# An LSTM with a residual, solved by sweeps: x's second block loaded, turned and copied later, with products of zeros between

### What does this kernel compute?

```python
# x: (8, 512, 256), h0 = cond: (8, 256), Wx and Wh: (256, 1024), b: (1024,)
xW = einsum('ntd,dg->ntg', x, Wx) + b
def step((prev_h, prev_c), xw_t):
    a = xw_t + prev_h @ Wh
    i, f, o = sigmoid(a[:, :256]), sigmoid(a[:, 256:512]), sigmoid(a[:, 512:768])
    g = tanh(a[:, 768:])
    next_c = f * prev_c + i * g
    next_h = o * tanh(next_c)
out = x + hs            # hs: h of all 512 steps
```

### What was edited?

ScalarE's queue loads x's second block behind Wx's I and F columns. TensorE turns that block only behind the products of units (0,0) and (0,1), with 2 and 4 products of zeros around the transposes, and clears the bank of unit (1,1) one unit later. ScalarE copies the block (x_high, xT) behind the first cell tanh and writes the bias of G and O of unit (1,1) one turn later. VectorE makes x_low of the second block in turn 4 and one quarter of wx_low in its former place. In the sweeps TensorE no longer waits a second time for gates that it has waited for in the same window. Two products of zeros behind unit (1,0) are gone with their wait.

```diff
--- before.py
+++ after.py
@@ -52,8 +52,7 @@
 
 ORDER = [G, O, I, F]
 
-BUSY = [3, 3, 1]
-FILL = [0, 0, 1, 0]
+BUSY = [3, 4, 2, 2, 4]
 BANK_ENDS = (O, F)
 
 LOW_FROM = 4
@@ -273,10 +272,6 @@
 
 
 
-    def pe_zeros(target, w=W):
-
-        nc.tensor.matmul(target, zeros[:, 0:P], zeros[:, 0:w], start=False, stop=True, skip_group_check=True)
-
     def pe_clear_z(pe, b, c, done, halves=(0, 1)):
         for half in halves:
             mm = nc.tensor.matmul(bank(b, c, half), nothing[:, 0:P], nothing[:, :], start=True, stop=True,
@@ -349,7 +344,7 @@
                 pe.wait_ge(wh_round_made[k], 1)
             pe.wait_ge(main.delta_made[b][k], m + 1)
             for target in range(C):
-                if k == 0:
+                if k == 0 and m not in list(REST) + LOW_FIRST + LOW_SECOND:
 
                     pe.wait_ge(main.gate_done[b][target], gates_by(m + 1))
                 pe_products(b, target, w, k, sent(m, k, before(b)), main.z_ready[b][target] if k == C - 1 else None)
@@ -786,9 +781,9 @@
         def _(act):
             act.dma_start(b_rows[0:GATES * C, :], b_in_dram.rearrange("(r n) -> r n", n=P)).then_inc(b_in, 16)
             act.dma_start(b_rows[GATES * C:, :], h0.rearrange("(r n) -> r n", n=P)).then_inc(b_in, 16)
-            load_x(act, 1)
             for k in range(KD):
                 load_wx(act, IF, k)
+            load_x(act, 1)
 
             nc.scalar.activation(spare[:, :], nc.const_aps.tensor(0.0, [P, 1], F32), ACT.Sigmoid)
             act_x_high(act, 0)
@@ -799,8 +794,6 @@
 
             act.wait_ge(z_started[1][1], 1)
             act_start_z(act, *UNITS[-1], [F], False)
-            act_x_high(act, 1)
-            act_xT(act, 1)
 
             turns = [(m, b, c) for m in range(SWEEPS) for b, c in UNITS]
             for now, following in zip([None] + turns, turns + [None]):
@@ -817,6 +810,8 @@
                 if now:
                     m, b, c = now
                     act_tanh_cell(act, main, m, b, c, m < CHEAP, m >= BY_TANH)
+                if now == turns[0]:
+                    act_x_high(act, 1)
                 if following and following[0] < CHEAP:
                     act_out_gate(act, *following[1:])
                 if following and following[0] >= BY_TANH:
@@ -824,7 +819,9 @@
                 for k in range(C):
                     if now and now[0] == LOW_FIRST[k] and now[2] == 0:
                         act_low_H(act, now[1], k)
-                if following == turns[1]:
+                if now == turns[0]:
+                    act_xT(act, 1)
+                if now == turns[1]:
                     act_start_z(act, *UNITS[-1], [G, O])
                 if following == turns[-1]:
                     act_wh_squares(act, 3)
@@ -862,7 +859,7 @@
                 for k in range(KD):
                     dve_wx_high(dve, half, k)
             dve_x_low(dve, 0)
-            dve_x_low(dve, 1)
+            dve_wx_low(dve, OG, 0)
 
 
             def product(*unit):
@@ -904,7 +901,9 @@
                     dve_delta(dve, *last)
                 if following:
                     dve_product(dve, main, *following, following[0] < CHEAP, following[0] >= BY_TANH)
-                if now in turns[4:12:2]:
+                if now == turns[4]:
+                    dve_x_low(dve, 1)
+                if now in turns[6:12:2]:
                     dve_wx_low(dve, OG if m == 1 else IF, b)
                 if now == turns[12]:
                     for k in range(C):
@@ -980,15 +979,17 @@
             pe.wait_ge(x_high_made, 1)
             pe.wait_ge(xT_copied, 1)
             pe_keep_busy(XT_BANK, BUSY[1])
-            pe_transpose_x(pe, 1)
-            pe.wait_ge(z_started[0][0], GATES)
-            pe_keep_busy(bank(0, 0, OG), BUSY[2])
+            pe.wait_ge(z_started[1][0], GATES)
+            pe_keep_busy(bank(1, 0, OG), BUSY[2])
             for b, c in UNITS:
                 if (b, c) == UNITS[2]:
+                    pe_keep_busy(bank(1, 0, OG), BUSY[3])
+                    pe_transpose_x(pe, 1)
+                    pe_keep_busy(bank(1, 0, OG), BUSY[4])
                     pe.wait_ge(x_high_made, BLOCKS)
+                if (b, c) == UNITS[3]:
                     pe.wait_ge(xT_copied, BLOCKS)
                     pe_clear_z(pe, *UNITS[-1], z_cleared, [1])
-                pe.wait_ge(x_high_made, b + 1)
                 pe.wait_ge(z_started[b][c], GATES)
                 for g in ORDER:
                     if g in (G, I):
@@ -998,10 +999,6 @@
                                               start=False, stop=True, skip_group_check=True)
                     if g in BANK_ENDS:
                         mm.then_inc(main.z_ready[b][c], 1)
-
-                for _ in range(FILL[UNITS.index((b, c))]):
-                    pe.wait_ge(main.gate_done[0][0], gates_by(1))
-                    pe_zeros(z_of(0, 0, G))
 
             pe.wait_ge(starts_made, 5)
             for m in range(SWEEPS - 1):
```

### What does the profiler show before the change?

The page is one execution under the profiler, slowest core; times in us unless marked ns, Lnnn a source line. Parts: engine busy times, 40 slices in busy tenths (PEclk is TensorE's granted clock), DMA queues, the critical chain, the costliest instruction groups (busy, mean ns, idle before and its releaser), DMA issues.

```text
span 106.7 us, 2026 instructions; the slowest of 8 cores (105.9 to 106.7 us)
## 1 busy us (share of the span) xinstructions
PE 85.2 (80%) x669; PEld 61.1 (57%) x669; DVE 98.3 (92%) x247; ACT 90.5 (85%) x228; POOL 4.2 (4%) x30
## 2 busy tenths in 40 slices
PE   5996874888988898888878898869677986759980
PEld 2533553655766576655766677646555773536670
DVE  0399989999999999999999999999999999998991
ACT  0597996988988798888999888999899999999770
POOL 7350000000000000000000000000000000000000
PEclk9999999999999999999999999999999999999998
DMA  3993900000000000000000000000000000000033
GB/s 66 251 256 64 313 34 0 3 9 0 0 0 0 0 6 0 0 0 0 0 6 0 3 0 0 0 0 6 3 0 0 0 0 0 0 6 0 0 99 101
DMA packets 1742, 3.27 MB, mean 31 GB/s; under 512 B 186, under 2 KB 708, under 8 KB 1732
## 3 DMA queue, kind: packets, MB, share of 16 engines
q1 hardware_dynamic: 1280, 2.36, 7.2%
q10 hardware_dynamic: 452, 0.79, 3.2%
HBM read 2.63 MB, written 0.52 MB: 30 GB/s over the span
## 4 chain that ended last, share of the span: by engine, by line
DVE 51%; ACT 15%; DMA 12%; issue 11%; PE 9%; SPq 1%; DVEq 0%
DVE cell L530 20%; DVE product L518 8%; DVE H_int L542 7%; DMA wx<-Wx 6%; DMA wh<-Wh 5%; DVE H L546 4%; ACT gates L438 3%; PE Z L363 3%; ACT gates L435 3%; ACT tanh_cell L459 3%; DVE delta L571 2%; PE Z L307 2%; DVE delta L558 2%; ACT gates L444 2%; ACT forget L454 1%
## 5 line engine op out<-in xcount | busy, mean ns | idle before, releaser
L307 PE MATMUL Z<-delta,wh_round 128*128 128x256 f16 x352 | 46.3, 274 | 13.2 <-DVE delta L571 4.1
L307 PEld LDWEIGHTS Z<-delta,wh_round 128*128 128x128 f16 x352 | 31.4, 98 | 26.5 <-DVE delta L558 8.1
L435 ACT ACTIVATE gates<-Z 128x256 f32<-128x256 f32 (+1 forms) x52 | 19.9, 382 | 1.4 <-PE Z L307 1.1
L530 DVE TENSOR_TENSOR_SCAN cell<-gates,cell,product 128x256 f32<-128x256 f16 (+1 forms) x20 | 14.9, 746 | 0.1
L441 ACT ACTIVATE gates<-Z 128x512 f16<-128x512 f32 x24 | 14.4, 600 | 0.6 <-PE Z L997 0.6
L459 ACT ACTIVATE tanh<-cell 128x256 f16<-128x256 f32 x24 | 10.0, 418 | 5.5 <-DVE cell L530 4.4
L530 DVE TENSOR_TENSOR_SCAN cell<-gates,product 128x256 f32<-128x256 f16 (+1 forms) x20 | 13.7, 684 | 0.1
L518 DVE TENSOR_TENSOR product<-gates 128x256 f16<-128x256 f16 (+1 forms) x40 | 13.5, 338 | 0.2
L459 ACT ACTIVATE tanh_cell<-cell 128x256 f32<-128x256 f32 x28 | 11.7, 419 | 1.5 <-DVE cell L530 1.2
L444 ACT ACTIVATE gates<-Z 128x768 f32<-128x768 f32 x16 | 13.0, 812 | 0.0
L542 DVE SCALAR_TENSOR_TENSOR H_int<-gates,tanh 128x256 int16<-128x256 f16 x24 | 9.8, 410 | 0.0
(11 more groups left out here) (100 smaller groups left out, 125.4 us busy)
## 6 DMA issues: line engine op xcount, KB each, us to landing
wh<-Wh SPq DMA_DIRECT2D x2, 512.0 KB, 5.4
wx<-Wx SPq DMA_DIRECT2D x2, 256.0 KB, 5.0
wx<-Wx ACTq DMA_DIRECT2D x2, 256.0 KB, 6.8
x_rows<-x SPq DMA_DIRECT2D x1, 256.0 KB, 2.9
x_rows<-x ACTq DMA_DIRECT2D x1, 256.0 KB, 4.8
out<-y_rows SPq DMA_DIRECT2D x1, 256.0 KB, 3.1
out<-y_rows SPq DMA_DIRECT2D x2, 128.0 KB, 1.9
b_rows<-b ACTq DMA_DIRECT2D x1, 4.0 KB
```

What stands on the lines that cost most here:

```text
L307: mm = nc.tensor.matmul(z_of(b, target, g), gate_w(w, k, g, target), moved, start=False, stop=True, skip_group_check=True)
L435: nc.scalar.activation(gate_of(tiles, b, c, G), z_of(b, c, G), ACT.Tanh, scale=DOWN).then_inc(s.gate_done[b][c], 1)
L530: nc.vector.tensor_tensor_scan(out=cell[c][:, t], data0=kept, data1=(product_16 if cheap else product)[c][:, t], initial=start, op0=ALU.mu ...
```

### How long did it take before?

| | |
|---|---|
| time, median of 3 runs | 109.03 us (108.97 to 109.08) |
| the profiled execution's own time | 108.52 us |
| its span, slowest core (all cores) | 106.7 us (105.9 to 106.7) |
| granted TensorE clock, both dies | 1.000 and 0.997 |
| busy share: VectorE, ScalarE, TensorE | 92%, 85%, 80% |
| VectorE's waits for transfers up to 22 us: Wx, Wh | 0.22 us, 0.29 us |

### What was predicted before the run?

VectorE, 92% busy behind about 19 us, keeps any start-up loss to the end. Unit (1,1)'s product 0.87 us late, next sweep's gates about 1.1 us late, 0.22 us gained at the first gates: taken as +1.0 us, 110.1 us (109.4 to 110.8).

### Did it help?

Run time went up by 1.1%.

The changed kernel took 110.83 us in the median of six executions (109.3 to 111.1), the kernel before 109.06 us beside it. The ratio is 1.0114, with a 95% interval of 1.0076 to 1.0152: 1.1% slower. 109.03 x 1.0114 is 110.27 us. The profiled execution took 109.3 us, its span was 107.5 us.

What follows compares the result with a forecast made beforehand.

Steps and rivals of the forecast that it cites:

- one chain on three engines: Start-up, unit (1,1): ScalarE's later bias terms delay TensorE's products, then the sigmoid gates, and VectorE's product by 0.87 us.
- The gain: Start-up: Wx's second half no longer behind x's second block; VectorE's 0.22 us wait goes, first gates at most that much earlier.
- ScalarE's gates of the second sweep: Behind unit (1,1): TensorE meets sixteen recurrent products, some 2.1 us, after its products, so these gates come about 1.1 us late.
- the moved x_low and wx_low and the waits that TensorE drops: VectorE's moved pieces are equal in size and TensorE's dropped waits had been met.
- a slack of 0.97 us: Gap between unit (1,1)'s gates and VectorE's product absorbs the move, Wx and Wh waits go: 108.6 us; chance of faster 0.10.
- TensorE bounds nothing by itself: Whole kernel: TensorE, working in order, only passes on what it waits for; no size given.

### Why the prediction of a slower kernel was right

The forecast was 110.1 us (109.4 to 110.8), 1.0 us slower, from one chain on three engines. By the ratio it is 110.27 us; the plain median of the six executions, 110.83 us, stands at the upper end of that range.

The main cause of the loss is that chain. Unit (1,1) is the last of a sweep's four turns, the second half of the hidden units in the second block of time. ScalarE's bias terms of this unit, which TensorE's products of the unit wait for, were moved behind another turn while two copies of x went in ahead of them. On the slowest core they end at 15.91 us instead of 13.64, and VectorE, which carries the rest of the kernel without pauses, waits 1.1 us for the unit's gates. With only these bias terms left out and all else of the change in place, VectorE's product moved from 17.54 to 16.38 us, the wait was gone, and the ratio was 1.0001 (0.9968 to 1.0035) instead of 1.0114 (1.0076 to 1.0152). Point by point:

- **The gain was forecast as 0.22 us**, VectorE's wait for Wx's last part. It was 0.25 us at the first product (11.13 to 10.88 us). It didn't reach the time: the changed kernel was run with six products of zeros in TensorE's new pause, and once more with x's second block loaded ahead again besides. The load order moved the median core's span by 0.45 us (107.85 for 107.4 us) and left the time the same (109.97 for 110.00 us), as the slowest of the eight cores is late either way (median 108.15 and 108.2 us).
- **The chain was forecast step by step**: the out gate ahead of the bias terms ends at 15.08 us, the bias terms at 15.95, TensorE's products at 16.98, the sigmoid gates at 17.60, and VectorE's product of the gates starts 0.87 us late. On the slowest core it measured 15.15, 15.91, 17.01, 17.65 us, and VectorE's product 17.68 for 16.73, 0.95 us late.
- **ScalarE's gates of the second sweep were forecast 1.1 us late.** They start 0.72 us late (18.15 for 17.43 us), and VectorE's first product of that sweep 0.92 us (19.25 for 18.33 us): the term was too large. In the 81 us behind, VectorE was as busy as before (79.93 for 79.96 us), and the spans differ by 0.8 us. That agrees with the forecast that the moved x_low and wx_low and the waits that TensorE drops change nothing; no run tested them by themselves.
- **That a slack of 0.97 us would absorb the move** was named as the way to a faster kernel: VectorE took unit (1,1)'s gates that long after their end. On the fastest core this slack was only 0.58 us (15.38 to 15.96). A good part of either move is absorbed by itself, and not of both. The best core's product of unit (1,1) starts at 15.96 us in the kernel before, at 16.36 with the copies of x late and the bias terms left out, at 16.35 with the bias terms late alone and TensorE's pause filled, and at 17.54 with both. The best spans go the same way: 105.9, 106.3, 106.2 and 107.3 us. Two delays of 0.4 us each made 1.6 us together. With the bias terms late VectorE already waits 0.31 us for the unit's gates, so the slack is used up, and the copies of x, which put the bias terms off from 13.69 to 14.90 us, pass on their 1.2 us whole.
- **"TensorE bounds nothing by itself" was the step that missed.** The change leaves a pause of 1.8 to 2.0 us ahead of unit (1,1)'s products, while ScalarE writes the bias. In five of nine executions one or two cores had a mean granted clock of 0.98 and spans 1.5 us or more longer than their neighbours' 107.4 us, and those executions took 110.7 to 110.9 us, the others 109.3 to 110.2. On such a core of a further execution, one of 111.47 us, the eight products behind the pause took 1.77 instead of 1.05 us. With six products of zeros in the pause no core of 96 was under 0.995, and the time was 110.00 us, ratio 1.0090 (1.0061 to 1.0119). So most of the loss is the chain, and a smaller part the clock, whose size stays open: 0.26 us by the ratios, whose intervals overlap, and up to 0.7 us by the medians. The forecast's total came near without the clock because the chain alone is worth what was forecast (109.03 x 1.0090 is 110.01 us) and the ratio shows little of the rest. That this unforeseen part came out small was luck.

The Trainium skill, in "TensorE: Matmul & The Clock Gate", section "What's actually happening", says that "the default state is throttled, and activity releases the throttle", with 1.2 and 2.4 GHz as the two levels. The traces here agree: behind pauses of TensorE of 2.03 and 2.21 us, in the changed kernel and in the kernel before with its bias terms late, the granted clock of a stretch of 2 us was 0.50, and on three cores the eight products took 1.67 to 1.87 us for 1.03 to 1.05. The section "HAM oscillation — how this bites in real kernels" of the same page tells of products that come behind a wait and start cold; on these three cores too it was the first products behind the wait, those that VectorE waited for. On two others the clock fell only behind them, and it depended on the core and the execution whether it fell at all.

### What carries over to other kernels?

Where engines hand one another the work in turns, ask of each operation that is moved who waits for its result, and add up all that now stands ahead of it on its own engine: two moves of which the slack absorbs a good part singly (0.4 us left of each here) can outrun it together (1.6 us). The cost is read from the one wait that is new on the engine without pauses (here 1.1 us of VectorE). A move that leaves TensorE without work ahead of products on that path, here for about 2 us, can cost a second time, on some cores and in some executions. Products of zeros in the pause kept the clock up, but one kernel that had them took 1.1 to 1.7 us more outside its span, for no cause that was found. The granted clock of every core shows such a fall, a single profile may not.

### What had not been expected of the hardware

- A pause in the start-up halved the clock on single cores only, and not in every execution. With a pause of 2.21 us, in the kernel before with the bias terms late, it was four of the eight cores of the profiled execution, 35 of 72 over nine, and that move cost 1.0076 (1.0038 to 1.0114) where its chain by itself, with the pause filled by eight products of zeros and no core fallen, left the slowest core's span at 107.15 us, against 107.2 us before.
- Where the clock falls decides its price. In the kernel before one core of the profiled execution fell too, with a mean of 0.984, and not right behind its pause of 1.40 us but one group of products later:

```profile
18.11 1.05 PE L307 MATMUL Z<-delta,wh_round 128*128 128x256 f16 x8 [1.40 <-DVE delta L556]
...
19.52 1.71 PE L307 MATMUL Z<-delta,wh_round 128*128 128x256 f16 x8 [0.36 <-DVE delta L556]
```

That core spans 106.7 us. In 34 executions of the kernel before, run beside, 60 of 272 cores had a mean granted clock of 0.980 to 0.984, with a median span of 106.95 us where the others have 106.5. In the changed kernel it was 6 of 72, at 109.0 us where the others have 107.4. So the change didn't bring falls of the clock into a kernel that had none: fewer cores fall, and a core that falls spans about 1.6 us more than the others instead of 0.4. The two profiles that show a fall, one of each kernel, have it earlier in the changed kernel, at unit (1,1)'s own products.
- The kernel before with its bias terms late and eight products of zeros in TensorE's pause took 2.86 to 3.44 us more than its longest span, all other executions 1.74 to 1.88 us. Its ratio was 1.0106 (1.0053 to 1.0159) although its spans were those of the kernel before. Spans and times were therefore both read; the cause is open.
